# Routing by a matmul, r by two weights, and layer 2's scans moved: a change of several parts to a four-part layer kernel

## The chip, the cores and the metric

The kernel runs on all 8 cores of one Trainium2 chip. Each core works alone on its share, with no exchange between cores. The metric is the device time of the slowest core in microseconds (us). An execution also has the span from its first to its last instruction, which is shorter.

## The reference, cut to what matters

`x` is 4 x 256 x 256 (batch, token, channel). Two layers follow one another; each is a gated scan, a mixer, a second gated scan and a feed-forward part, with a residual sum around each pair:

```python
x = x + attn(cond(x, fside, fside, w, u, cond_512))          # softmax attention, 16 heads
x = x + ffn(cond(x, ...))                                    # 2 of 8 experts, chosen per batch element
x = x + rwkv(cond(x, ...))                                   # 32 heads of 8 channels
x = x + fp8_linear(cond(x, ...))
# cond: forward and backward scans over the tokens
num = nf + nb - ekv + euk * v;  den = df + db - ek + euk
out = sigmoid(r) * num / max(den, 1e-8) * (0.8 + 0.2 * tf)
# ffn: one choice of two experts for the whole sequence
gate, top_idx = top_k(softmax(x0 @ switch_w.T + switch_b), 2)
# rwkv: token mixing with the token before
xx = shift(x) - x;  xr = x + xx * time_maa_r;  r = xr @ Wr.T     # also k, v, g
att = r @ k * w_mat;  y = att @ v + r @ state * wb               # then normalised per head, * silu(g) @ Wo.T
```

## The kernel before, in words

Each core computes one batch element for all of its 256 tokens as far as the second layer's mixing, and from there its own half (`OWN` = 128 tokens, at the offset `own`, read from the word `offset`). Channels lie on the 128 partitions, in two blocks `k` (`NB` = 2), tokens along the free axis. There is no scheduler: the order of the instructions on each engine is written out by hand, and engines wait on named semaphores (`s["z1"]` and so on). `link(ins)` makes an engine wait for its own instruction, `step` and `after` do it later.

- The scans of the four gates depend only on `fside` and are spread over VectorE's queue as filler: layer l (0 to 3 are the four gates), `m` = 1 the denominator, `m` = 0 the numerator, forward and `back`, two blocks each. GpSimd adds up gate 1 and, for the own half, gate 3; VectorE adds up gate 2 (L1043 to L1069) and takes `quotient(l)`.
- First attention: TensorE makes the scores twice (rows for the maxima, columns for the weights), VectorE takes maxima and `max_into_q`, ScalarE the exponentials and, as filler, `decay_mask` rows of `wmask`. The weighted sums with their denominators stand in four banks; ScalarE copies them to `zaug` (L488), `turn` transposes them, VectorE normalises (L1058, L1060), `turn_back` transposes again, and the o projection and a sigmoid give `z1`.
- The router: switch logits from `z1` on TensorE (L726), masked and reduced (L1082, L1084), summed by a `ones` matmul, L1086 reads them; top two, then each partition selects the weights of its two experts (`chosen`, `gather`), `bd1` and `bd2` are block-diagonal copies of them; `zF` is the experts' output, w3 follows (L754), whose sums start before with `again`, `z1` and x.
- RWKV: VectorE computes `zpad` (L1154), its difference with the token before, and mixes r, k, v, g from it (L1149); TensorE projects each; `rm` is r spread over four masked copies (L1176); four score batches (`rwkv_scores`), each masked by `decay_scores` (L1199); a state for the tokens of the other half; `rwkv_out`, variances, and the normalisation `yn`. x2 of the own half is picked by two diagonal matrices (`pick`).
- The tail: the last sigmoid, eight rounding steps to fp8, a small bf16 matmul, and out.

`wvc` is the v weight with the mean over each head's eight channels (`wvm`, L1037, L1038) taken off. `keep_warm(n)` issues n matmuls of zeros. TensorE's queue begins so:

```python
pe.wait_ge(s["still"], 1)
keep_warm(13)
```

## Time and profile before

| | us |
|---|---|
| median of 3 runs | 88.03 (87.8 to 88.11) |
| the profiled execution | 88.17 |
| its spans, 8 cores | 85.5 to 86.1 (core 0: 86.1) |
| busy, page of the profile | TensorE 72.0, VectorE 73.0, ScalarE 48.8, GpSimd 23.5 |

Times in the profile count from a core's first instruction. PE is TensorE's matmuls, DVE is VectorE, ACT ScalarE, POOL GpSimd; DVEq is VectorE's sequencer. The page is of one core, with a span of 85.8 us; the time lines are of core 0 unless another is named. A row of a time line merges equal instructions: its duration runs from the first start to the last end.

### The profile page before, as it was taken

What the parts mean: (1) busy time and instruction counts of PE and PEld (TensorE: products, weight loads), DVE (VectorE), ACT (ScalarE), POOL (GpSimd) and SP (SyncE); (2) the same over time, 40 slices, a digit from 0 to 9 for tenths busy, and PEclk for the clock granted to TensorE, in tenths of its full rate; (3) what the DMA queues carried; (4) which work ended last, traced back from release to release, by engine and by line L of the source; (5) the groups of instructions that cost most, each with busy time, mean ns of one, the idle gap of its engine ahead of it and who ended that gap; (6) DMA issues with size and microseconds to landing.
All of it is one profiled execution on the core that took longest, in us unless ns stands there. A gap on an engine that the chain in (4) does not pass through costs nothing.

```text
span 85.8 us, 1642 instructions; the slowest of 8 cores (85.5 to 86.1 us)
## 1 busy us (share of the span) xinstructions
PE 72.0 (84%) x602; PEld 49.1 (57%) x602; DVE 73.0 (85%) x180; ACT 48.8 (57%) x113; POOL 23.5 (27%) x32
## 2 busy tenths in 40 slices
PE   4965976899999695998998999899999999977210
PEld 2312634684754362566684587674877979866110
DVE  0089999999959999999899689897999999985790
ACT  0555176599999969799596009956013093418300
POOL 7100000000799999700550000000039101920000
PEclk9999999999999999999999999999999999999985
DMA  0659899998980000099998000000000000000001
GB/s 7 181 115 174 218 293 342 315 328 297 303 332 19 0 0 0 8 141 221 206 218 183 15 0 0 0 0 0 0 0 0 8 0 4 0 0 0 0 0 61
DMA packets 2457, 8.56 MB, mean 100 GB/s; under 512 B 402, under 2 KB 1298, under 8 KB 1938
## 3 DMA queue, kind: packets, MB, share of 16 engines
q1 hardware_dynamic: 1872, 6.23, 24.8%
q0 software_dynamic: 288, 2.10, 12.7%
q10 hardware_dynamic: 290, 0.14, 0.6%
q8 instruction: 4, 0.07, 0.3%
q14 instruction: 3, 0.02, 0.1%
HBM read 8.33 MB, written 0.13 MB: 99 GB/s over the span
## 4 chain that ended last, share of the span: by engine, by line
PE 50%; DVE 32%; ACT 7%; DMA 4%; issue 3%; DVEq 1%
PE bank L564 5%; PE bank L797 5%; DMA small<-in_small 4%; PE bank L605 4%; PE bank L558 4%; PE bank L766 4%; PE bank L834 3%; PE bank L773 3%; DVE fwd_even L906 3%; ACT L403 3%; PE bank L571 3%; DVE bwd_even L904 3%; DVE row_max L1006 3%; DVE row_max L998 3%; PE bank L748 2%
## 5 line engine op out<-in xcount | busy, mean ns | idle before, releaser
L409 ACT ACTIVATE wmask<-consts,numbers 128x128 f32<-128x128 f32 x32 | 9.9, 395 | 0.8 <-DVE numbers L977 0.8
L403 ACT ACT_TABLE_LOAD x6 | 7.7, 1283 | 2.4 <-issue 2.3
L571 PE MATMUL bank<-still 128*128 128x512 bf16 x24 | 7.1, 460 | 1.1 <-POOL still L314 1.1
L326 POOL TENSOR_TENSOR eu<-eu,fk 128x512 f32<-128x512 f32 x2 | 2.5, 1272 | 19.6 <-DVE bwd_odd L904 19.6
L558 PE MATMUL bank<-consts_bf 128*128 128x512 bf16 x24 | 6.7, 381 | 1.4 <-DVE q_heads L1013 1.4
L459 ACT ACTIVATE probs<-bank 128x1024 f32<-128x1024 f32 x6 | 5.8, 1023 | 1.4 <-PE bank L564 1.3
L376 POOL TENSOR_TENSOR eu<-eu,fown 128x256 f32<-128x256 f32 x1 | 0.7, 729 | 19.5 <-DVE rest L1176 19.5
L906 DVE TENSOR_TENSOR_SCAN fwd_even<-numbers,seq 128x256 f32<-128x256 f32 x8 | 5.8, 745 | 0.0
L571 PEld LDWEIGHTS bank<-still 128*128 128x128 bf16 x24 | 2.7, 115 | 4.8 <-issue 2.2
L904 DVE TENSOR_TENSOR_SCAN bwd_even<-seq,numbers 128x255 f32<-128x255 f32 x8 | 5.2, 665 | 0.0
L906 DVE TENSOR_TENSOR_SCAN fwd_odd<-numbers,seq 128x256 f32<-128x256 f32 (+1 forms) x8 | 5.2, 675 | 0.0
L904 DVE TENSOR_TENSOR_SCAN bwd_odd<-seq,numbers 128x255 f32<-128x255 f32 (+1 forms) x8 | 5.1, 668 | 0.0
L558 PEld LDWEIGHTS bank<-consts_bf 128*128 128x128 bf16 x24 | 2.2, 97 | 4.7 <-DVE q_heads L1013 2.3
L1199 DVE TENSOR_TENSOR probs<-bank,wmask 128x1024 f32<-128x1024 f32 x4 | 4.8, 1208 | 0.0
L998 DVE TENSOR_REDUCE row_max<-bank 128x4 f32<-128x1024 f32 x4 | 4.8, 1210 | 0.0
L797 PE MATMUL bank<-rest,q_heads 32*128 32x128 f32 x64 | 4.6, 283 | 0.0
L797 PEld LDWEIGHTS bank<-rest,q_heads 32*128 32x128 f32 x64 | 3.9, 186 | 1.0 <-issue 0.7
L605 PE MATMUL bank<-z,weights 128*128 128x256 f32 x16 | 3.9, 386 | 0.2 <-DVE z L971 0.2
L921 DVE TENSOR_SCALAR numbers<-small 128x8 f32<-128x8 f32 x1 | 0.2, 170 | 4.3 <-DMA small<-in_small 4.3
L605 PEld LDWEIGHTS bank<-z,weights 128*128 128x128 f32 x16 | 2.9, 189 | 1.1 <-DVE z L971 0.6
L564 PE MATMUL bank<-k_heads,q_heads 32*128 32x256 f32 (+1 forms) x64 | 3.5, 341 | 0.0
L564 PE MATMUL bank<-q_heads,k_heads 32*128 32x256 f32 (+1 forms) x64 | 3.5, 341 | 0.0
(232 smaller groups left out, 185.2 us busy)
## 6 DMA issues: line engine op xcount, KB each, us to landing
switch<-in_switch SPq DMA_DIRECT2D x1, 2048.0 KB, 15.5
wmask<-in_own POOLq DMA_DIRECT2D x2, 1024.0 KB, 12.0
weights<-in_weights SPq DMA_DIRECT2D x1, 1280.0 KB, 18.3
weights<-in_weights SPq DMA_DIRECT2D x1, 768.0 KB, 7.4
weights<-in_weights SPq DMA_DIRECT2D x1, 512.0 KB, 9.3
consts<-in_consts SPq DMA_DIRECT2D x1, 345.0 KB, 8.5
fk<-in_fside SPq DMA_DIRECT2D x1, 256.0 KB, 3.4
x<-in_x SPq DMA_DIRECT2D x1, 256.0 KB, 3.2
```

The costliest lines, as they stand in the source:

```text
L403: A.add_instruction(mybir.InstLoadActFuncSet(name=nc.get_next_instruction_name(), act_func_set_id=which))
L409: A.activation(wmask[:, h], const("negd"), ACT.Exp, scale=lam[:, h:h + 1]).then_inc(s["wmask"], 1)
L459: A.activation(probs[:, 2 * u + rp], pair(base + 2 * rp)[:].rearrange("p (b n) -> p b n", b=2), ACT.Exp, scale=D0 ** -0.5).then_inc(s["pro ...
L558: mm(four(base + g, n), identb, mask[kind].unsqueeze(1).to_broadcast([P, 512 // n, n]), start=True, stop=False)
L564: last = mm(four(base + g, n)[:, b], left(rows, e, c), right(rows, e, c), start=False, stop=(b == len(blocks) - 1), tile_position=(32 * g, 0))
L571: mm(bk(at), still[:, 0:P], still[:], start=True, stop=True)
L605: last = mm(bk(at)[:, 0:T], mat(name + "0")[:, k, o * P:(o + 1) * P], z0[:, k], start=(k == 0), stop=(k == NB - 1))
L797: last = mm(pair((4, 0)[n % 2])[:, 512 * rr + e * P:512 * rr + (e + 1) * P], kown[rows, kb], rm[rows, kb, e], start=True, stop=True, tile_ ...
L904: return V.tensor_tensor_scan(b, seq[:, m, k, 1:T][:, ::-1], decay.to_broadcast([P, T - 1]), 0.0, ALU.add, ALU.mult)
L906: return V.tensor_tensor_scan(f, decay.to_broadcast([P, T]), seq[:, m, k], 0.0, ALU.mult, ALU.add)
L998: V.reduce_max(wide_max(kb, rp), pair(base + 2 * rp)[:].rearrange("p (g e t) -> p g e t", g=2, e=2), axis=X).then_inc(s["max_done"], 1)
L1199: V.tensor_tensor(masked[:, n].rearrange("p r n -> p (r n)"), pair((4, 0)[n % 2])[:], wmask[:, h:h + 8].rearrange("p h t -> p (h t)"), ALU ...
```

## The change

- Start: TensorE waits for `offset` and loads `own` into a register, ahead of its first warm-up matmul.
- First attention: the scaling of `wvm` goes into `wvc`; ScalarE copies two of the four `zaug` groups, VectorE the other two. Layer 2's last scans come behind the normalisation, its numerator sums into the router, behind `hot` and behind `b2s`. GpSimd's product for layer 2 waits for the switch logits, its clearing of `vm` for the transposes.
- Router: each expert's numbers lie once on the partitions; `hot` sets all but the chosen ones to zero, and a matmul with `place` puts the chosen ones on every partition. The fp8 weights' unpacking (`w16`) comes ahead of the logits, one of gate 3's scans behind them.
- RWKV: ScalarE scales r's weights into two (`mat("r1")` by 1 - maa_r, `wr_back` by maa_r), and TensorE multiplies them with `zpad` at the own tokens and one token back, where a mix was. The warm-up matmuls ahead of it are 2, not 11. The mixes of the other half and of g come behind `rm` and `rdec`. Scores are made in two batches over four row groups. The own half of x2 is read through the register. The token sums go over four, then two and two column groups.
- Tail: the fp8 scale's four steps come behind `yn`.

The diff, cut to its core (eight columns of indent taken off):

```diff
-  "bdm": 8, "iota": E, "negj": 1, "eps": 1}
+  "bdm": 8, "place": P, "iota": 1, "negj": 1, "eps": 1}
...
     pool.wait_ge(s["eukv"], 3)
-    pool.wait_ge(s["rec"], 2)
-    G.tensor_tensor(eu[:, 2, 1], fwds[0][:, 1], rec[:, 2], ALU.mult).then_inc(s["rec_used"], 1)
...
+    pool.wait_ge(s["t_full"], NB)
     G.memset(vm[:].rearrange("p g e c -> p (g e c)"), 0.0).then_inc(s["vm_cleared"], 1)
+    pool.wait_ge(s["rec"], 2)
+    pool.wait_ge(s["lg_full"], 1)
+    G.tensor_tensor(eu[:, 2, 1], fwds[0][:, 1], rec[:, 2], ALU.mult).then_inc(s["rec_used"], 1)
...
-    for n in range(len(GROUPS)):
+    for n in (0, 2):
         act.wait_ge(s["av_full"], n + 1)
         A.activation(zaug[:, n], bk(n)[:, 0:T], ACT.Copy).then_inc(s["zaug"], 1)
...
-    for n in range(2):
-        A.activation(pick[:, n], ident, ACT.Identity, scale=col(FIRST_COL + n), bias=0.0).then_inc(s["pick"], 1)
     act.wait_ge(s["in_w8"], 16)
     A.activation(w16[:], w8[:].bitcast(I8), ACT.Copy).then_inc(s["w16"], 1)
+    act.wait_ge(s["in_rwkv"], 16)
+    link(A.activation(keep_r, col(MAA_COL["r"], NB), ACT.Copy, scale=-1.0, bias=1.0))
+    for k in range(NB):
+        link(A.activation(wr_back[:, k], mat("r1")[:, k], ACT.Identity, scale=col(MAA_COL["r"] + k), bias=0.0))
+        A.activation(mat("r1")[:, k], mat("r1")[:, k], ACT.Identity, scale=keep_r[:, k:k + 1],
+                     bias=0.0).then_inc(s["wr"], 1)
...
-    A.activation(flat(kown[:]), bk(1)[:, 0:M], ACT.Copy).then_inc(s["kown"], 1)
+    A.activation(flat(kown[:]), bk(6)[:, 0:M], ACT.Copy).then_inc(s["kown"], 1)
     act.wait_ge(s["v1_full"], 1)
-    A.activation(vsb[:], bk(2)[:, 0:C], ACT.Copy).then_inc(s["v1_out"], 1)
     act.wait_ge(s["vm_cleared"], 1)
-    A.activation(vm_blocks, bk(2)[:, C:2 * C].rearrange("p (g e c) -> p g e c", g=8, e=GH),
+    A.activation(vm_blocks, bk(2)[:, 0:C].rearrange("p (g e c) -> p g e c", g=8, e=GH),
                  ACT.Copy).then_inc(s["vm"], 1)
+    act.wait_ge(s["v1_full"], 2)
+    A.activation(vsb[:], bk(3)[:, 0:C], ACT.Copy).then_inc(s["v1_out"], 1)
...
+    pe.wait_ge(s["in_offset"], 16)
+    own = pe.value_load(offset[0:1, 0:1], min_val=0, max_val=OWN)
     pe.wait_ge(s["still"], 1)
     keep_warm(13)
...
-        pe.wait_ge(s["zaug"], (3, 4)[kb])
+        pe.wait_ge(s[("zaug", "zaug_odd")[kb]], 2)
...
+        if o == 0:
+            pe.wait_ge(s["in_expert"], 16)
+            pe.wait_ge(s["hot"], 1)
+            pe.wait_ge(s["in_consts"], 16)
+            mm(bk(1)[:, 64:64 + TOPK * EB], const("place"), hot[:].rearrange("p k c -> p (k c)"), start=True,
+               stop=True).then_inc(s["chosen_full"], 1)
...
-    keep_warm(11, 4)
-    pe.wait_ge(s["mixr"], NB)
-    channels(0, "r1", lambda k: mixr[:, k]).then_inc(s["r1_full"], 1)
+    keep_warm(2, 4)
+    for k in range(NB):
+        pe.wait_ge(s["wr"], k + 1)
+        pe.wait_ge(s["z2"], k + 1)
+        for o in range(NB):
+            for n, w in enumerate((mat("r1"), wr_back)):
+                last = mm(bk(o)[:, 0:OWN], w[:, k, o * P:(o + 1) * P], zpad[:, k, bass.ds(own + 1 - n, OWN)],
+                          start=(k == 0 and n == 0), stop=(k == NB - 1 and n == 1))
+    last.then_inc(s["r1_full"], 1)
     pe.wait_ge(s["mixk"], 1)
-    channels(1, "k1", lambda k: mixk[:, k, OWN:T]).then_inc(s["k1_full"], 1)
-    def rwkv_scores(n):
-        kb, rp = divmod(n, 2)
-        if n >= 2:
-            pe.wait_ge(s["masked"], n - 1)
+    channels(6, "k1", lambda k: mixk[:, k, OWN:T]).then_inc(s["k1_full"], 1)
+    def rwkv_scores(kb):
+        pe.wait_ge(s["rm"], kb + 1)
+        if kb == 0:
+            pe.wait_ge(s["kown"], 1)
+            pe.wait_ge(s["gel"], 4)
+            pe.wait_ge(s["rdec"], 1)
         else:
-            pe.wait_ge(s["kown"], 1)
-            pe.wait_ge(s["rm"], 2)
-            if n == 0:
-                pe.wait_ge(s["gel"], 4)
-            else:
-                pe.wait_ge(s["rdec"], 1)
+            pe.wait_ge(s["masked"], 2)
         for e in range(GH):
-            for rr in range(2):
-                rows = slice(32 * (2 * rp + rr), 32 * (2 * rp + rr) + 32)
-                last = mm(pair((4, 0)[n % 2])[:, 512 * rr + e * P:512 * rr + (e + 1) * P], kown[rows, kb],
-                          rm[rows, kb, e], start=True, stop=True,
-                          tile_position=(32 * (2 * rp + rr), 0))
-        last.then_inc(s["score_full"], 1)
+            for g in range(RG):
+                rows = slice(32 * g, 32 * g + 32)
+                last = mm(pair((4, 0)[g // 2])[:, 512 * (g % 2) + e * P:512 * (g % 2) + (e + 1) * P],
+                          kown[rows, kb], rm[rows, kb, e], start=True, stop=True, tile_position=(32 * g, 0))
+                if e == GH - 1 and g % 2 == 1:
+                    last.then_inc(s["score_full"], 1)
...
-    tokens(2, wvc[:], mixv, range(TB)).then_inc(s["v1_full"], 1)
+    tokens(2, wvc[:], mixv, 1).then_inc(s["v1_full"], 1)
     rwkv_scores(0)
     pe.wait_ge(s["mixk"], 2)
-    tokens(3, mat("k1"), mixk, [0]).then_inc(s["kT_full"], 1)
-    rwkv_scores(1)
+    tokens(6, mat("k1"), mixk, 0).then_inc(s["kT_full"], 1)
+    pe.wait_ge(s["mixv"], 2)
+    tokens(3, wvc[:], mixv, 0).then_inc(s["v1_full"], 1)
...
-    rwkv_scores(2)
-    def rwkv_out(kb):
-        dst = bk(3 - kb)[:, 0:OWN]
+    rwkv_scores(1)
+    def from_state(kb):
         pe.wait_ge(s["state"], 1)
         pe.wait_ge(s["rdec"], 1)
-        mm(dst, state[:, kb], rdec[:, kb], start=True, stop=False)
+        mm(bk(3 - kb)[:, 0:OWN], state[:, kb], rdec[:, kb], start=True, stop=False)
         pe.wait_ge(s["vm"], 1)
-        for rp in range(2):
...
+    def from_tokens(kb, groups):
+        pe.wait_ge(s["masked"], 2 * kb + groups[-1] // 2 + 1)
+        for e in range(GH):
+            for g in groups:
+                last = mm(bk(3 - kb)[32 * g:32 * g + 32, 0:OWN], vm[:, 4 * kb + g, e],
+                          masked[:, 2 * kb + g // 2, g % 2, e * P:(e + 1) * P],
+                          start=False, stop=(e == GH - 1), tile_position=(0, 32 * g))
+        return last
...
-    rwkv_out(0)
-    rwkv_scores(3)
+    from_state(0)
+    from_tokens(0, range(RG)).then_inc(s["y_full"], 1)
+    mm(bk(OUT_BANK[0])[:, 0:OWN], ident, x2[:, 0, bass.ds(own, OWN)], start=True, stop=False)
+    from_state(1)
+    from_tokens(1, (0, 1))
     variance(0)
-    pe.wait_ge(s["pick"], 2)
+    from_tokens(1, (2, 3)).then_inc(s["y_full"], 1)
+    variance(1)
     pe.wait_ge(s["gate_terms"], 1)
-    for o in range(NB):
-        for n in range(2):
-            mm(bk(OUT_BANK[o])[:, 0:OWN], pick[:, n], x2[:, o, n * OWN:(n + 1) * OWN], start=(n == 0),
-               stop=False)
-    rwkv_out(1)
-    variance(1)
+    mm(bk(OUT_BANK[1])[:, 0:OWN], ident, x2[:, 1, bass.ds(own, OWN)], start=True, stop=False)
...
     dve.wait_ge(s["in_rwkv"], 16)
-    link(V.reduce_sum(wvm[:], mat("v1").rearrange("p k (h c) -> p (k h) c", c=D1), axis=X))
-    wvm_ready = step(V.tensor_scalar(wvm[:], wvm[:], 1.0 / D1, None, ALU.mult))
+    wvm_ready = step(V.reduce_sum(wvm[:], mat("v1").rearrange("p k (h c) -> p (k h) c", c=D1), axis=X))
...
-    after(step(scans(2, 0, True)))
-    def quotient(l):
+    for n in (1, 3):
+        dve.wait_ge(s["av_full"], n + 1)
+        V.tensor_copy(zaug[:, n], bk(n)[:, 0:T]).then_inc(s["zaug_odd"], 1)
+    def quotient(l, k):
         dve.wait_ge(s["rec_used"], l)
-        V.scalar_tensor_tensor(ratio[:, l], eu[:, l, 1], 2.0, eu[:, l, 0], ALU.subtract,
+        V.scalar_tensor_tensor(ratio[:, l, k], eu[:, l, 1, k], 2.0, eu[:, l, 0, k], ALU.subtract,
                                ALU.mult).then_inc(s["ratio"], 1)
+    def num_times(k):
+        return step(V.tensor_tensor(eu[:, 2, 0, k], eu[:, 2, 0, k], rec[:, 2, k], ALU.mult))
...
-    quotient(1)
-    link(V.tensor_tensor(fwds[0][:, 0], fwds[0][:, 0], bwds[0][:, 0], ALU.add))
-    dve.wait_ge(s["eukv"], 3)
-    link(V.tensor_tensor(eu[:, 2, 0], eu[:, 2, 0], fwds[0][:, 0], ALU.add))
-    dve.wait_ge(s["rec"], 2)
-    num2 = step(V.tensor_tensor(eu[:, 2, 0], eu[:, 2, 0], rec[:, 2], ALU.mult))
+    for k in range(NB):
+        quotient(1, k)
+    num_back = step(scans(2, 0, True))
     dve.wait_ge(s["num_sum1"], 1)
     dve.wait_ge(s["den_max1"], 1)
-    dve.wait_ge(s["ratio"], 1)
+    dve.wait_ge(s["ratio"], NB)
...
+    dve.wait_ge(s["w16"], 1)
+    link(V.tensor_scalar(w16[:].bitcast(U16), w16[:].bitcast(U16), 0x017F, 7, ALU.bitwise_and,
+                         ALU.logical_shift_left))
+    V.tensor_scalar(wbf[:].rearrange("p k o -> p (k o)"), w16[:].bitcast(F16), 256.0, None,
+                    ALU.mult).then_inc(s["wbf"], 1)
...
+    scan(3, 0, False, 0)
...
+    V.tensor_scalar(below[:], top[:], top[:, 0:1], None, ALU.subtract).then_inc(s["below"], 1)
     link(V.max_index(topi[:], top[:], logit[:]))
     link(V.tensor_copy(topf[:], topi[:]))
     dve.wait_ge(s["in_expert"], 16)
-
...
+    V.scalar_tensor_tensor(hot[:], inner(topf[:, 0:TOPK], EB), const("iota"), outer(expert[:], TOPK),
+                           ALU.is_equal, ALU.mult).then_inc(s["hot"], 1)
+    after(num_back)
+    both = step(V.tensor_tensor(fwds[0][:, 0], fwds[0][:, 0], bwds[0][:, 0], ALU.add))
+    dve.wait_ge(s["chosen_full"], 1)
     for k in range(TOPK):
-        last = V.tensor_tensor(bd[:, 0, k].rearrange("p (h c) -> p h c", h=8), outer(ew[:, k, 0:DH], 8),
+        last = V.tensor_tensor(bd[:, 0, k].rearrange("p (h c) -> p h c", h=8), outer(chosen[:, k, 0:DH], 8),
                                inner(const("bdm"), DH), ALU.mult)
     last.then_inc(s["bd1"], 1)
+    V.tensor_copy(ew[:], chosen).then_inc(s["ew"], 1)
...
-    g = step(V.reciprocal(gate[:], sgn[:]))
...
+    link(V.reciprocal(gate[:], sgn[:]))
+    link(V.tensor_tensor(gate[:], gate[:], sgp[:], ALU.mult))
+    link(V.reduce_sum(gsum[:, 0:1], gate[:], axis=X))
     link(V.reciprocal(gsum[:, 1:2], gsum[:, 0:1]))
     link(V.tensor_scalar(gate[:], gate[:], gsum[:, 1:2], None, ALU.mult))
-    after(e)
+    dve.wait_ge(s["ew"], 1)
...
+    after(both)
+    dve.wait_ge(s["eukv"], 3)
+    link(V.tensor_tensor(eu[:, 2, 0], eu[:, 2, 0], fwds[0][:, 0], ALU.add))
+    dve.wait_ge(s["rec"], 2)
+    num_times(0)
+    num2 = num_times(1)
     after(wvm_ready)
-    V.tensor_tensor(wvc[:].rearrange("p k (h c) -> p (k h) c", c=D1),
-                    mat("v1").rearrange("p k (h c) -> p (k h) c", c=D1), inner(wvm[:], D1),
-                    ALU.subtract).then_inc(s["wvc"], 1)
+    V.scalar_tensor_tensor(wvc[:].rearrange("p k (h c) -> p (k h) c", c=D1), inner(wvm[:], D1), -1.0 / D1,
+                           mat("v1").rearrange("p k (h c) -> p (k h) c", c=D1), ALU.mult,
+                           ALU.add).then_inc(s["wvc"], 1)
...
-        z2 = step(V.scalar_tensor_tensor(zpad[:, k, 1:T + 1], sig[:, 2, k], gain, ratio[:, 2, k], ALU.mult,
-                                         ALU.mult))
-    after(z2)
+        V.scalar_tensor_tensor(zpad[:, k, 1:T + 1], sig[:, 2, k], gain, ratio[:, 2, k], ALU.mult,
+                               ALU.mult).then_inc(s["z2"], 1)
+    dve.wait_ge(s["z2"], NB)
     link(V.tensor_tensor(diff[:, :, OWN:T], zpad[:, :, bass.ds(own, OWN)], zpad[:, :, bass.ds(own + 1, OWN)],
                          ALU.subtract))
-    for k in range(NB):
-        mix(mixr[:, k], "r", zpad[:, k, bass.ds(own + 1, OWN)], diff[:, k, OWN:T], k).then_inc(s["mixr"], 1)
+    def mix_own(dst, name):
+        for k in range(NB):
+            last = mix(dst[:, k], name, zpad[:, k, bass.ds(own + 1, OWN)], diff[:, k, OWN:T], k)
+        return last
+    def mix_front(dst, name):
+        for k in range(NB):
+            last = mix(dst[:, k, 0:OWN], name, zpad[:, k, 1:OWN + 1], diff[:, k, 0:OWN], k)
+        return last
+    mix_own(mixk[:, :, OWN:T], "k").then_inc(s["mixk"], 1)
     front = step(V.tensor_tensor(diff[:, :, 0:OWN], zpad[:, :, 0:OWN], zpad[:, :, 1:OWN + 1], ALU.subtract))
-    for k in range(NB):
...
+    mix_own(mixv[:, :, OWN:T], "v").then_inc(s["mixv"], 1)
...
-        V.tensor_tensor(rm[:, k], outer(bk(0)[:, k * OWN:(k + 1) * OWN], GH), inner(col(QUAD_COL, GH), OWN),
+        V.tensor_tensor(rm[:, k], outer(bk(k)[:, 0:OWN], GH), inner(col(QUAD_COL, GH), OWN),
                         ALU.mult).then_inc(s["rm"], 1)
     dve.wait_ge(s["decay_rows"], 1)
-    V.tensor_tensor(flat(rdec[:]), bk(0)[:, 0:M], wp[:].rearrange("p k t -> p (k t)"),
+    V.tensor_tensor(rdec[:], pair(0)[:].rearrange("p (k n) -> p k n", k=NB)[:, :, 0:OWN], wp[:],
                     ALU.mult).then_inc(s["rdec"], 1)
-    for k in range(NB):
...
+    after(front)
+    mix_front(mixk, "k").then_inc(s["mixk"], 1)
+    mix_front(mixv, "v").then_inc(s["mixv"], 1)
+    mix_own(mixg, "g").then_inc(s["mixg"], 1)
...
                     ALU.mult).then_inc(s["kdec"], 1)
-    scan(3, 0, False, 0)
     decay_scores(1)
     scan(3, 0, False, 1)
+    scan(3, 0, True, 0)
...
-    scan(3, 0, True, 0)
+    scan(3, 0, True, 1).then_inc(s["scan_done"], 1)
     decay_scores(2)
-    scan(3, 0, True, 1).then_inc(s["scan_done"], 1)
+    decay_scores(3)
...
-    decay_scores(3)
...
-        if k == 0:
-            dve.wait_ge(s["w16"], 1)
-            link(V.tensor_scalar(w16[:].bitcast(U16), w16[:].bitcast(U16), 0x017F, 7, ALU.bitwise_and,
-                                 ALU.logical_shift_left))
-            V.tensor_scalar(wbf[:].rearrange("p k o -> p (k o)"), w16[:].bitcast(F16), 256.0, None,
-                            ALU.mult).then_inc(s["wbf"], 1)
+    dve.wait_ge(s["in_iscale"], 16)
+    link(V.tensor_copy(iscale, iscale_bf[:]))
+    V.tensor_scalar(oscale, iscale, col(WS_COL), None, ALU.mult)
+    link(V.reciprocal(rscale, iscale))
+    link(V.tensor_scalar(rscale, rscale, gain, None, ALU.mult))
     dve.wait_ge(s["rec_used"], 3)
     V.scalar_tensor_tensor(rat3[:], own_euk[:], 2.0, own_eukv[:], ALU.subtract,
```

## Rows read from the trace of the kernel before

**Rows 1.** Page of the profile: shares of the chain that ended last, by engine.

```profile
PE 50%; DVE 32%; ACT 7%; DMA 4%; issue 3%; DVEq 1%
```

**Rows 2.** Time line of TensorE, core 0: start us, us, what [idle before it].

```profile
1.09 5.16 PE L571 MATMUL bank<-still 128*128 128x512 bf16 x13 [1.09 <-POOL still L314]
...
16.60 3.29 PE L605 MATMUL bank<-z,weights 128*128 128x256 f32 x14 [0.22 <-DVE z L971]
```

**Rows 3.** Time line of VectorE at the start, core 0.

```profile
4.55 0.17 DVE L921 TENSOR_SCALAR numbers<-small 128x8 f32<-128x8 f32 x1 [4.55 <-DMA small<-in_small]
...
11.85 0.40 DVE L949 SCALAR_TENSOR_TENSOR den<-bank,sig 128x256 f32<-128x256 f32 x1
```

**Rows 4.** Line 1026, core 0: durations in ns, then first and last start.

```profile
L1026 DVEq TENSOR_LOAD <-offset x1: 556/556/556, 22.1 to 22.1; - x1
L1026 DVEq FUSED_REGOPS  x1: 228/228/228, 22.7 to 22.7; - x1
```

**Rows 5.** Time line of TensorE at the start, core 4, then core 3.

```profile
1.09 4.30 PE L571 MATMUL bank<-still 128*128 128x512 bf16 x13 [1.09 <-POOL still L314]
...
1.09 5.73 PE L571 MATMUL bank<-still 128*128 128x512 bf16 x13 [1.09 <-POOL still L314]
```

**Rows 6.** Time line of first attention, core 0.

```profile
31.80 1.27 POOL L347 TENSOR_TENSOR eu<-eu,rec 128x512 f32<-128x512 f32 x1
31.84 1.28 DVE L1038 TENSOR_SCALAR wvm<-wvm 128x64 f32<-128x64 f32 x1
...
33.49 1.27 ACT L409 ACTIVATE wmask<-consts,numbers 128x128 f32<-128x128 f32 x4
...
35.31 4.01 ACT L459 ACTIVATE probs<-bank 128x1024 f32<-128x1024 f32 x4 [0.54 <-PE bank L564]
```

**Rows 7.** Chain that ended last, in order of time, core 0.

```profile
39.52 0.94 ACT zaug L488 x3
...
44.97 0.39 ACT sig L497
```

**Rows 8.** Time line between attention and router, core 0.

```profile
45.23 0.69 DVE L1069 TENSOR_TENSOR eu<-eu,rec 128x512 f32<-128x512 f32 x1
```

**Rows 9.** Page of the profile, costliest groups: busy us, mean ns | idle before.

```profile
L906 DVE TENSOR_TENSOR_SCAN fwd_odd<-numbers,seq 128x256 f32<-128x256 f32 (+1 forms) x8 | 5.2, 675 | 0.0
```

**Rows 10.** Time line of VectorE in the router, core 0.

```profile
49.74 0.17 DVE L1086 TENSOR_TENSOR logit<-bank,small 128x8 f32<-128x8 f32 x1 [0.48 <-PE bank L733]
...
53.86 0.62 DVE L1128 SCALAR_TENSOR_TENSOR bd<-ew,gate,consts 128x128 f32<-128x128 f32 x2
...
55.77 0.48 DVE L1141 TENSOR_SCALAR rec<-bank,b2s 128x256 f32<-128x256 f32 x1 [0.31 <-PE bank L748]
```

**Rows 11.** Time line of VectorE in RWKV, core 0.

```profile
58.51 0.88 DVE L1154 SCALAR_TENSOR_TENSOR k_heads<-sig,numbers,ratio 128x256 f32<-128x256 f32 x2 [0.41 <-ACT sig L518]
...
60.90 2.18 DVE L1149 SCALAR_TENSOR_TENSOR zaug<-probs,small,k_heads 128x128 f32<-128x128 f32 x8
63.00 1.28 DVE L1176 TENSOR_TENSOR rest<-bank,small 128x512 f32<-128x512 f32 x2
...
64.53 0.98 DVE L1149 SCALAR_TENSOR_TENSOR probs<-probs,small,k_heads 128x128 f32<-128x128 f32 x2
...
66.18 1.22 DVE L1199 TENSOR_TENSOR probs<-bank,wmask 128x1024 f32<-128x1024 f32 x1
...
73.66 1.22 DVE L1199 TENSOR_TENSOR probs<-bank,wmask 128x1024 f32<-128x1024 f32 x1
```

**Rows 12.** Time line of GpSimd, core 0.

```profile
64.56 0.80 POOL L379 TENSOR_TENSOR fwd_odd<-fwd_odd,bwd_odd 128x256 f32<-128x256 f32 x1
```

**Rows 13.** Time line of TensorE: four row groups, then two.

```profile
36.14 1.17 PE L564 MATMUL bank<-q_heads,k_heads 32*128 32x128 f32 x32
...
69.31 1.16 PE L797 MATMUL bank<-rest,q_heads 32*128 32x128 f32 x16
```

**Rows 14.** Time line of VectorE near the end, core 0.

```profile
80.35 0.62 DVE L1249 SCALAR_TENSOR_TENSOR zT<-sig,numbers 128x128 f32<-128x128 f32 x2 [0.64 <-ACT sig L546]
```

More of the change, by code:

```diff
@@ L1165, in _ @@
-            after(front)
-            for k in range(NB):
-                mix(mixv[:, k, OWN:T], "v", zpad[:, k, bass.ds(own + 1, OWN)], diff[:, k, OWN:T], k)
-                last = mix(mixv[:, k, 0:OWN], "v", zpad[:, k, 1:OWN + 1], diff[:, k, 0:OWN], k)
-            last.then_inc(s["mixv"], 1)
-            for k in range(NB):
-                last = mix(mixk[:, k, 0:OWN], "k", zpad[:, k, 1:OWN + 1], diff[:, k, 0:OWN], k)
-            last.then_inc(s["mixk"], 1)
+            def mix_own(dst, name):
+                for k in range(NB):
+                    last = mix(dst[:, k], name, zpad[:, k, bass.ds(own + 1, OWN)], diff[:, k, OWN:T], k)
+                return last
```

71 lines of the change are left out of this document (17 added, 54 removed).

## The prediction

> **What bounds the kernel now.** I read the page first: most of the span lies on a chain that changes hands between TensorE and VectorE, and the rest of it is mostly ScalarE [rows 1]. DMA ends no wait after the first loads. So I followed the chain in order of time and then the time line of each engine, stage by stage, asking each time which wait ends last. The profiled execution took 88.17 us with a span of 86.1 us on its slowest core, core 0; all times below are core 0's before, and the sum is a shift in that execution. It lies 0.14 us above the median of the three runs, 88.03 us, so the forecast is that median plus the shift. 0.3% (0.26 us) is about what can be told from no change.
>
> **The start.** Before, TensorE's 13 warm-up matmuls begin at 1.09 us and take 5.16 us; everything real comes after [rows 2]. The changed kernel puts a wait for `offset` and a register load ahead of them. `offset` is the third DMA on ScalarE's queue; the first, `small`, is waited for until 4.55 us [rows 3], so `offset` hardly lands before. VectorE's load of the same word takes 0.56 and 0.23 us of its sequencer [rows 4]. The warm-ups thus start at about 4.55 + 0.79 = 5.35 us instead of 1.09. Queued behind them are the sums of layer 0's denominators. The burst ends at 5.35 + 5.16 = 10.5, and twelve matmuls of 256 columns (11 steps of 0.224, from 14 in 3.29 us [rows 2], and 0.38 for the last) bring the second sum to 13.3 less the overlap of burst and sums, 0.15: 13.2. `den_max(1)`, which waits for it, ran at 11.85 [rows 3], and VectorE has no idle time from there to the first projection: +1.35 us. The burst is 4.30 us on core 4 and 5.73 on core 3 [rows 5], which gives +0.5 and +1.9; the slowest of eight cores counts, so I take +1.5. Bounds: 0 (free load and the shortest burst: 4.55 + 4.15 + 2.84 = 11.5, before 11.85), and +4 if the sums' own matmuls run at half pace too (twelve more steps of 0.224 on top of 1.9 is 4.6, less some that have warmed). The larger `consts` (512 more bytes a partition) delays ScalarE's first masks, which have idle time before and behind them: 0.
>
> **First attention.** L1038 scales 64 columns in 1.28 us, because it starts beside GpSimd's L347 and ends with it [rows 6]; it stands ahead of `max_into_q(1)` on the chain. It goes (the factor moves into `wvc`). The next exponentials could start 1.28 earlier, but ScalarE is at its masks until 33.49 + 1.27 = 34.76, against 35.31 now: -0.55. Each of the four `zaug` copies is then half on VectorE: `turn(0)` waited for three copies, 0.94 us [rows 7], now for two, the second of which must wait for its matmuls: -0.15 (0 to -0.3). VectorE pays with two copies, where it would otherwise wait for the same turn.
>
> **Sigmoid to z1.** The first sigmoid ends at 44.97 + 0.39 = 45.36 [rows 7], and VectorE is at L1069 until 45.9 [rows 8]. Layer 2's numerator sums leave this place; its last two scans come in, 1.2 us at 0.60 from start to start (twice 0.675, less the overlap) [rows 9], and with two quotients of 0.4 they end as the sigmoid does: -0.45. The router's logits come 1.15 us earlier.
>
> **Router.** Added ahead of the logits' read: the two `w16` steps, in VectorE's idle time; and one scan, 0.6 us, in 0.48 us of idle [rows 10]. The GpSimd product that is moved to `lg_full` (as long as L347, 1.27 us) runs just then, and the scan reads two SBUF operands as L1149 does (below), so I add 0.3: logits -0.75. From logits to `bd2`, 53.86 - 49.74 = 4.12 before, four selects (L1096) and two reductions (L1100) go, half of them laid between the gates' small steps; one small select, the `place` matmul, `both` (0.6) that covers it, and a copy come: I put it at 3.4, no more than 4.1 and no less than 2.7. Behind `bd2` the numerator sum (0.69 as L1069, and its wait: 0.72) and the products (0.68) now stand ahead of `wvc` and `zF`: +1.40. Together +0.7, of which 0.31 us of idle before L1141 is free [rows 10]. `zF(0)`, and with it w3 and the next gate, comes only 0.75 - 0.7 + 0.31, about 0.4 us earlier. TensorE's `place` matmul waits for `hot` with four matmuls and the identity behind it (1.35 us); it then starts h about 0.5 earlier than before, so it is covered. Bounds of this part: 0 to -1.1.
>
> **RWKV.** z2 to `rm` is 58.51 to 63.00, most of it mixes at 0.263 (8 in 2.18 us, the last of them 0.34) [rows 11]. Two for r vanish into the weights, and four more (front halves) move behind `rm`: 6 x 0.263 = 1.6. r itself is sixteen matmuls from the first z2 half, 0.13 apart, so ready at 60.8, just ahead. `rm` starts at 63.00 - 0.4 - 1.6 = 61.0. Between `rm` and the first masked scores there were 3.18 us with two mixes (0.98) and the scale's four steps (0.67), which leave; six mixes come. Undisturbed they are 1.6 and the scores start at 61.0 + 3.18 - 0.98 - 0.67 + 1.6 = 64.1, 2.05 earlier than 66.18. But two mixes took 0.98 instead of 0.263 + 0.34 = 0.61 when GpSimd's L379 ran [rows 11, 12], and GpSimd's three sums follow `rm(1)` as before, so until 65.1. About one mix gets through between two of them; three are left at the end: scores start at 65.8, -0.4. I take this, as the same pair of lines shows it. To the last masked scores it was 73.66 - 66.18 = 7.48; less one scan (0.6) and the gate terms, now behind (1.02), 5.86: they start at 71.7, -2.0. TensorE is no bound there: scores over four row groups are 32 matmuls in 1.17 us, where two groups gave 16 in 1.16 [rows 13], so four batches of 1.1 us become two. The wait for `state` covers the token sums. The second output's first half is done before the last mask: -0.3. ScalarE's last table load follows the squares of k = 1 as before. The scale's four steps, now behind `yn`, are 0.7 us in the 0.64 us that VectorE stood idle before L1249 [rows 14]: +0.1.
>
> **Sum:** -2.0 - 0.3 + 0.1 = -2.2 from the stages (the earlier gains are in the -0.4), +1.5 at the start: -0.7 us. That is 87.5 us in the profiled execution and 87.3 us as a median.
>
> **Rivals.** (a) The mixes are not held up by GpSimd: all six pass and the rest follows, -1.6 more, 85.7 us. For it: L379 may be the one that waits; against it, 0.98. The Trainium skill (SBUF — State Buffer, Who interferes with whom) says that whichever of the two starts first holds the shared pair for its whole instruction; by strict turns the mixes would lose, as I assumed. (b) The register load is hidden: `offset` lands with `small`'s first bytes and the bursts are short, start +0.3, 86.1 us. For it: core 4's burst; against it, 4.55 us. (c) Slower: the start costs more than the stages give, from +2.2 us on. TensorE now stands idle until 5.35, its clock rises from the lower of its two levels (1.2 GHz; core 3's 512-column matmuls lie (5.73 - 0.6) / 12 = 0.43 apart) only after the burst, and some of layer 0's sums run at that level: six slow ones of twelve add 1.3 to the 1.9 of core 3's burst, so +3.2 at the start, +1.0 in all, 89.0 us. For it: core 3's burst of 5.73, all at the low level. Against it: other cores rose inside the burst. The Trainium skill (TensorE: Matmul & The Clock Gate, Part 1: The HAM clock gate) says the throttled state is the default and activity releases it; by that rule an idle start simply moves the whole warm-up and can spill into real work. (d) The RWKV reordering only exchanges waits (token sums or the k = 0 chain on ScalarE end last): stages -1.5, 88.0 us.
>
> **Chances.** Forecast 0.48 (own range 86.5 to 88.1), (a) 0.17, (b) 0.12, (c) 0.16, (d) 0.07. Faster by over 0.3%: all of (a) and (b) and 0.38 of the forecast, 0.67. Same: 0.07 of the forecast and 0.05 of (d), 0.12. Slower: (c) and the rest, 0.21. The range from 85.6 to 88.7 leaves out half of (a) and half of (c).
>
> **What would show it.** Right: warm-ups starting near 5.3 us and `den_max(1)` near 13.2; L1013's second half right behind the reduction; `turn(0)` after two copies; zF(0) limited by VectorE, not by e; mixes of 0.5 us and more beside GpSimd's sums; masked scores back to back at the end. Wrong: a wait of TensorE for `hot` that delays h, a VectorE wait for `state` or `score_full`, a lower granted clock after 55 us, or `den_max(1)` at its old place.

## The result and the profile after

The changed kernel takes 87.38 us (median of 6 runs, 86.99 to 87.48) against 87.94 us for the kernel before (6 runs, 87.79 to 88.11): a ratio of 0.992, with a 95% interval from 0.989 to 0.995. So it is faster by 0.6 us. Its profiled execution, the slowest of the six, took 87.48 us; the slowest span, on core 7, is 85.7 us, where the slowest before was core 0's, 86.1. In a few executions the cores of one die run at a lower granted clock and the time is some per cent longer; all medians here leave those out.

The page's shares of the chain after the change, to be laid beside [rows 1]: TensorE gave up 8 points, VectorE and ScalarE took 2 each, and "issue" doubled.

```profile
PE 42%; DVE 34%; ACT 9%; issue 6%; DMA 3%; ACTq 1%; DVEq 1%
```

The chain of waits of core 7 after the change, its start (start us, us, what). The warm-ups, which ran from 1.09 before [rows 2], are now a link of the chain:

```profile
1.64 2.60 DMA offset<-in_offset
4.23 0.89 issue
5.12 5.72 PE bank L580 x13
10.85 0.63 PE bank L591 x2
...
13.67 0.42 DVE den L965
```

The word lands at 4.23, the register load costs 0.89 us of TensorE's queue, the burst 5.72 (the longest kind of [rows 5]), and the sums stand behind it. `den_max(1)` (L965 here) runs at 13.67, where [rows 3] had 11.85: +1.82. These are the slowest cores of the two executions; over all eight cores the mean of this start went from 11.48 to 13.27, +1.79.

VectorE's time line of core 7 after the change gives the rest; the rows that answer to them stand in [rows 10], [rows 11] and [rows 14] and below the table:

```profile
42.28 0.26 DVE L1078 RECIPROCAL rden<-bank 128x16 f32<-128x16 f32 x1 [0.27 <-PE bank L666]
...
46.50 0.88 DVE L1092 SCALAR_TENSOR_TENSOR z<-sig,numbers,ratio 128x256 f32<-128x256 f32 x2 [0.91 <-ACT sig L501]
...
49.93 1.13 DVE L922 TENSOR_TENSOR_SCAN fwd_odd<-numbers,seq 128x256 f32 x1
50.98 0.13 DVE L1109 TENSOR_TENSOR logit<-bank,small 128x8 f32<-128x8 f32 x1
...
54.44 0.61 DVE L1138 SCALAR_TENSOR_TENSOR bd<-ew,gate,consts 128x128 f32<-128x128 f32 x2
...
57.35 0.48 DVE L1157 TENSOR_SCALAR rec<-bank,b2s 128x256 f32<-128x256 f32 x1
...
60.10 0.88 DVE L1171 SCALAR_TENSOR_TENSOR k_heads<-sig,numbers,ratio 128x256 f32<-128x256 f32 x2 [0.35 <-ACT sig L526]
...
63.00 1.28 DVE L1193 TENSOR_TENSOR rest<-bank,small 128x512 f32<-128x512 f32 x2
...
67.25 1.21 DVE L1211 TENSOR_TENSOR probs<-bank,wmask 128x1024 f32<-128x1024 f32 x1
...
71.99 2.33 DVE L1211 TENSOR_TENSOR probs<-bank,wmask 128x1024 f32<-128x1024 f32 x2
...
77.86 0.29 DVE L1240 TENSOR_TENSOR eu<-eu 128x128 f32<-128x128 f32 x1 [0.84 <-ACT eu L549]
...
79.95 0.61 DVE L1258 SCALAR_TENSOR_TENSOR zT<-sig,numbers 128x128 f32<-128x128 f32 x2
```

ScalarE's first exponentials of the second half, core 7 after, answer to those of [rows 6]:

```profile
36.51 3.86 ACT L463 ACTIVATE probs<-bank 128x1024 f32<-128x1024 f32 x4
```

Subtracting the start's 1.82 from each shift leaves what the stages gave. (The last masked scores are the second of the pair at 71.99: 73.11.)

| event | before | after | shift | stages alone | predicted |
|---|---|---|---|---|---|
| z1 [rows 8] | 45.84 | 46.50 | +0.66 | -1.16 | -1.15 |
| logits [rows 10] | 49.74 | 50.98 | +1.24 | -0.58 | -0.75 |
| `zF(0)` [rows 10] | 55.77 | 57.35 | +1.58 | -0.24 | -0.4 |
| z2 [rows 11] | 58.51 | 60.10 | +1.59 | -0.23 | -0.4 |
| `rm` [rows 11] | 63.00 | 63.00 | 0 | -1.82 | -2.0 |
| first masked scores [rows 11] | 66.18 | 67.25 | +1.07 | -0.75 | -0.4 |
| last masked scores [rows 11] | 73.66 | 73.11 | -0.55 | -2.37 | -2.0 |
| tail [rows 14] | 80.35 | 79.95 | -0.40 | -2.22 | -2.2 |

Three rows of VectorE before, core 0, complete the comparison: the reciprocals of first attention, z1, and the last row that waits for ScalarE ahead of the tail (L1240 after the change).

```profile
41.27 0.26 DVE L1058 RECIPROCAL rden<-bank 128x16 f32<-128x16 f32 x1 [0.42 <-PE bank L655]
...
45.84 0.87 DVE L1075 SCALAR_TENSOR_TENSOR z<-sig,numbers,ratio 128x256 f32<-128x256 f32 x2
...
78.49 0.29 DVE L1230 TENSOR_TENSOR eu<-eu 128x128 f32<-128x128 f32 x1 [1.13 <-ACT eu L540]
```

The scan at 49.93 after the change runs beside this product of GpSimd, until 50.52:

```profile
49.25 1.27 POOL L376 TENSOR_TENSOR eu<-fwd_even,rec 128x512 f32<-128x512 f32 x1 [5.45 <-PE bank L737]
```

The six mixes between `rm` and the first masked scores show GpSimd's hand. VectorE's and GpSimd's time lines in short windows, core 7, then all mixes (L1166) of the core in ns (min/median/max):

```profile
64.53 0.99 DVE L1166 SCALAR_TENSOR_TENSOR zaug<-probs,small,k_heads 128x128 f32<-128x128 f32 x2
64.57 0.80 POOL L383 TENSOR_TENSOR fwd_odd<-fwd_odd,bwd_odd 128x256 f32<-128x256 f32 x1
...
64.78 0.73 DVE L1166 SCALAR_TENSOR_TENSOR zaug<-probs,small,k_heads 128x128 f32<-128x128 f32 x1
65.45 0.72 POOL L384 TENSOR_TENSOR eu<-eu,fwd_odd 128x256 f32<-128x256 f32 x1
...
66.24 0.56 DVE L1166 SCALAR_TENSOR_TENSOR zaug<-probs,small,k_heads 128x128 f32<-128x128 f32 x1
66.26 0.85 POOL L385 TENSOR_SCALAR eu<-eu 128x256 f32<-128x256 f32 x1
...
66.72 0.60 DVE L1166 SCALAR_TENSOR_TENSOR probs<-probs,small,k_heads 128x128 f32<-128x128 f32 x2
...
L1166 DVE SCALAR_TENSOR_TENSOR zaug<-probs,small,k_heads x8: 345/350/878, 61.6 to 66.2; 128x128 f32<-128x128 f32 x8
```

The mix of 64.78 ends at 65.51, 0.14 us after L383 (64.57 + 0.80 = 65.37). While the two-input sums run, one mix gets through for each; the longest, 0.878 us, is the third mix, beside L384, and each of the eight cores has one of 0.875 to 0.879. L385 has one input: the fourth mix, which starts 0.02 us ahead of it, still takes 0.56, and the last two, which start behind it, their normal 0.34 each.

### The profile page after: what moved, and what is told of

It is laid out like the page before. It is cut to its first block, busy times and chain, and to the rows that moved or that the text cites. A ratio compares the mean times of both kernels' runs of the same rounds, so it can differ in the third digit from the quotient of the medians.

```text
span 85.6 us, 1648 instructions; the slowest of 8 cores (84.3 to 85.7 us)
## 1 busy us (share of the span) xinstructions
PE 68.8 (80%) x598; PEld 47.8 (56%) x599; DVE 71.7 (84%) x178; ACT 49.9 (58%) x114; POOL 24.0 (28%) x32
## 4 chain that ended last, share of the span: by engine, by line
PE 42%; DVE 34%; ACT 9%; issue 6%; DMA 3%; ACTq 1%; DVEq 1%
PE bank L580 7%; ACT probs L463 4%; PE bank L573 4%; PE bank L616 4%; DVE zaug L1166 4%; DMA offset<-in_offset 3%; DVE row_max L1022 3%; PE bank L567 3%; PE bank L851 2%; PE bank L720 2%; PE bank L649 2%; PE bank L688 2%; PE bank L737 2%; DVE fwd_odd L922 2%; PE bank L771 2%
## 5 line engine op out<-in xcount | busy, mean ns | idle before, releaser
L580 PE MATMUL bank<-still 128*128 128x512 bf16 x14 | 6.1, 612 | 5.2 <-DMA offset<-in_offset 5.2
L580 PEld LDWEIGHTS bank<-still 128*128 128x128 bf16 x15 | 2.0, 139 | 8.3 <-issue 8.2
L922 DVE TENSOR_TENSOR_SCAN fwd_even<-numbers,seq 128x256 f32<-128x256 f32 x8 | 6.4, 821 | 0.0
L1166 DVE SCALAR_TENSOR_TENSOR zaug<-probs,small,k_heads 128x128 f32<-128x128 f32 x8 | 3.5, 489 | 0.0
L440 ACT ACTIVATE rec<-den 128x256 f32<-128x256 f32 x2 | 0.8, 417 | 4.2 <-DVE den L965 4.2
```

The source lines that it names most:

```text
L580: mm(bk(at), still[:, 0:P], still[:], start=True, stop=True)
L922: return V.tensor_tensor_scan(f, decay.to_broadcast([P, T]), seq[:, m, k], 0.0, ALU.mult, ALU.add)
L1166: return V.scalar_tensor_tensor(dst, dz, col(MAA_COL[name] + k), z, ALU.mult, ALU.add)
```

## Experiments

One table for all, by the number of its heading. The second column is each kernel's median in us, the third its ratio to the kernel before, run on the same chip, with a 95% interval; the fourth is the mean span of the eight cores, the fifth the time of an execution less its longest span, both as medians. On the first chip (experiments 1 to 4) the kernel before took 88.05 us with a mean span of 85.75, on the second (5 to 8) 88.01 and 85.75, on the third (9 to 12) 88.28 and 85.79; around its longest span lie 1.96, 1.89 and 1.94 us.

| | us | ratio | mean span | around the span |
|---|---|---|---|---|
| changed kernel | 87.38 | 0.992 (0.989 to 0.995) | 84.84 | 1.78 |
| 1 load late | 85.60 | 0.971 (0.968 to 0.974) | 83.46 | 1.78 |
| 2 before, load early | 90.03 | 1.024 (1.018 to 1.029) | 87.21 | 1.88 |
| 3 GpSimd late | 86.45 | 0.980 (0.976 to 0.984) | 83.72 | 1.95 |
| 4 before, fold alone | 88.30 | 1.001 (0.999 to 1.004) | 85.07 | 2.93 |
| 5 four warm-ups | 85.91 | 0.975 (0.973 to 0.977) | 83.53 | 1.81 |
| 6 = 1 and 3 | 85.33 | 0.969 (0.967 to 0.971) | 82.49 | 2.38 |
| 7 = 1, fold undone | 86.27 | 0.980 (0.978 to 0.982) | 84.11 | 1.80 |
| 8 = 1, mixes first | 86.01 | 0.978 (0.976 to 0.980) | 83.39 | 1.79 |
| 9 = 1, scan early | 85.22 | 0.969 (0.963 to 0.975) | 83.04 | 1.87 |
| 10 = 1, 3, scan early | 84.62 | 0.958 (0.955 to 0.962) | 82.03 | 2.27 |
| 11 = 1, sums back | 86.14 | 0.977 (0.973 to 0.980) | 84.16 | 1.78 |
| 12 = 1, copies on ScalarE | 85.59 | 0.971 (0.966 to 0.976) | 83.49 | 1.83 |

**1. The register load behind the warm-ups, and 2. the load alone, in the kernel before.**

```diff
-    pe.wait_ge(s["in_offset"], 16)
-    own = pe.value_load(offset[0:1, 0:1], min_val=0, max_val=OWN)
     pe.wait_ge(s["still"], 1)
     keep_warm(13)
+    pe.wait_ge(s["in_offset"], 16)
+    own = pe.value_load(offset[0:1, 0:1], min_val=0, max_val=OWN)
```

(Experiment 2 puts the two lines ahead in the kernel before.)

> The changed kernel, with TensorE's wait for offset and its register load behind the 13 warm-up matmuls instead of ahead of them. Theory: the start costs the changed kernel 2.1 us (core 7: den_max(1) at 13.67 instead of 11.59) and nothing later gives it back, so the time falls from 87.4 to about 85.3 us, den_max(1) is back near 11.6 to 11.9, and the warm-ups start at 1.09. Rival: a kernel that starts earlier runs into another wait (the DMA of the accumulated own masks, or the first masks on ScalarE), and gains under 1 us, 86.4 us or more.

> The kernel before, with the wait for offset and a register load ahead of the warm-ups, its value used by nothing. Theory: the start alone costs 1.5 to 2.1 us, 89.4 to 90.0 us. Rival: the kernel before has slack behind the start that the changed one lost, so it costs under 0.8 us, below 88.7 us.

Time lines of experiment 1, core 1: TensorE's burst, then the second half of `den_max(1)` on VectorE.

```profile
1.09 4.92 PE L580 MATMUL bank<-still 128*128 128x512 bf16 x13 [1.09 <-POOL still L316]
...
11.26 0.40 DVE L965 SCALAR_TENSOR_TENSOR den<-bank,sig 128x256 f32<-128x256 f32 x1
```

And of experiment 2, core 5, the same two:

```profile
5.22 5.60 PE L571 MATMUL bank<-still 128*128 128x512 bf16 x13 [5.22 <-DMA offset<-in_offset]
...
13.45 0.43 DVE L951 SCALAR_TENSOR_TENSOR den<-bank,sig 128x256 f32<-128x256 f32 x1 [0.20 <-PE bank L586]
```

Taken away, the early load gives 1.8 us back (1.4 in the mean span); added alone, it costs 2.0 (1.5 in the mean span). Both theories held in their mechanism; experiment 1 came 0.3 us short of its 85.3. The order of these two lines costs more than any other part that was measured alone, and behind the burst the load costs nothing that the time shows. With 88.05 against 85.60, everything else is worth 2.4 us.

**3. GpSimd's own-token product and its three sums wait for the gate's mixes.**

```diff
-    pool.wait_ge(s["rm"], 1)
+    pool.wait_ge(s["mixg"], 1)
```

> The changed kernel, with GpSimd's product and three sums of the last gate waiting for the last mix (mixg) instead of the first rm. Theory: VectorE's six mixes behind rm take 1.6 us instead of the 2.8 they take beside GpSimd, the first masked scores start 1.1 us earlier after rm, and the time falls by 0.8 to 1.1 us to 86.3 to 86.6. Rival: the first scores then wait for TensorE or the sums disturb the scans behind them, and the time stays within 0.3 us of 87.4.

Core 0 of experiment 3: `rm` and four of the mixes on VectorE's time line, the first masked scores, GpSimd's first sum, the next scan, and all mixes that write `zaug` in ns.

```profile
62.15 1.28 DVE L1193 TENSOR_TENSOR rest<-bank,small 128x512 f32<-128x512 f32 x2
...
63.67 1.13 DVE L1166 SCALAR_TENSOR_TENSOR zaug<-probs,small,k_heads 128x128 f32<-128x128 f32 x4
...
65.25 1.22 DVE L1211 TENSOR_TENSOR probs<-bank,wmask 128x1024 f32<-128x1024 f32 x1
...
66.21 0.63 POOL L383 TENSOR_TENSOR fwd_odd<-fwd_odd,bwd_odd 128x256 f32<-128x256 f32 x1
...
67.84 0.84 DVE L922 TENSOR_TENSOR_SCAN fwd_odd<-numbers,seq 128x256 f32 x1
...
L1166 DVE SCALAR_TENSOR_TENSOR zaug<-probs,small,k_heads x8: 341/344/352, 60.8 to 64.5; 128x128 f32<-128x128 f32 x8
```

No mix is longer than 0.352 us now, four take 1.13 where they took 2.27 (64.53 to 66.80), and from `rm` to the first masked scores it is 65.25 - 62.15 = 3.10 us instead of 4.25. The time falls by 0.9 us, as the theory had it. GpSimd's first sum, 2.5 us later counted from `rm` (66.21 - 62.15 against 64.57 - 63.00), does not slow the masked scores: these read one input from PSUM and keep their 1.22 us. Not all is free: the scan behind them, which runs with GpSimd's L385, takes 0.84 us (0.84 to 0.86 on the eight cores) for the 0.68 that it had.

**4. In the kernel before, only the 1/D1 step moved into `wvc`, and 7. the same step put back beside experiment 1.**

```diff
-    link(V.reduce_sum(wvm[:], ...))
-    wvm_ready = step(V.tensor_scalar(wvm[:], wvm[:], 1.0 / D1, None, ALU.mult))
+    wvm_ready = step(V.reduce_sum(wvm[:], ...))
```

(The subtraction that makes `wvc` changes with it, to the form with -1.0 / D1 that the diff of the change shows; experiment 7 puts both back.)

> The kernel before, with one part of the change: the factor 1/8 of wvm moved into wvc, so that the small scaling beside GpSimd's product is gone. Theory: -0.55 to -0.6 us (the exponentials start when ScalarE's masks end), 87.4 us. Rival: it is 1.28 us of VectorE on the chain, so the gain is over 1 us, 86.9 us or less; or the scans behind take the stall over and nothing is gained.

> The version with the late register load, with the 1/D1 step of wvm put back in first attention ahead of the second reduction for the exponentials. Theory (the step held by GpSimd's product was worth 0.55 to 0.65 us there, and what hid it when it alone was taken out of the kernel before is not on the chain but around the span): the spans 0.6 longer than without it and the time 86.2 us. Rival (the step is worth nothing measured, as when it alone was taken out of the kernel before): 85.6 to 85.8 us.

In experiment 4 the time did not move, but the spans did, by 85.75 - 85.07 = 0.68 us, and what lies around the span grew from a median of 1.96 us to 2.93 (2.5 to 3.3 in its 12 runs). So the time alone speaks for the second half of its rival, and the spans for the theory. Experiment 7 answers it: 0.65 us in the mean span and 0.7 in the time, with 1.8 us around it, as its theory had it. Its VectorE and GpSimd time lines, core 5, show the step held until L349 is over:

```profile
31.68 1.29 DVE L1054 TENSOR_SCALAR wvm<-wvm 128x64 f32<-128x64 f32 x1
...
31.65 1.27 POOL L349 TENSOR_TENSOR eu<-eu,rec 128x512 f32<-128x512 f32 x1
```

The step is worth 0.65 us, close to the prediction's 0.55. What added 1 us outside the spans in experiment 4 stays open: the trace ends where the span does. Experiments 6 and 10 have 0.4 to 0.6 us of the same.

**5. Four warm-up matmuls for 13, the load still ahead** (`keep_warm(4)`).

> The changed kernel with 4 warm-up matmuls in place of 13, the wait for offset and the register load still ahead of them. Theory (the 2.1 us at the start are a late burst plus the sums behind it, one after the other): the 4 matmuls at the lower level, 0.43 apart, end at 5.12 + 1.9 = 7.0; the first sums' operands are there at 7.2; the twelve sum matmuls then run partly at the lower level (0.43 apart in place of 0.215): den_max(1)'s first half at about 12.3 in place of 13.67, so about -1.3 us, 86.1. Rival (c) of the prediction, carried over (with a late and short warm-up the clock stays low into the layer's sums and projections): den_max(1) at 13.7 or later and no gain, 87.4 or more.

TensorE's time line, core 2, and VectorE's `den_max(1)`:

```profile
5.27 1.88 PE L580 MATMUL bank<-still 128*128 128x512 bf16 x4 [5.27 <-DMA offset<-in_offset]
...
8.03 1.06 PE L595 MATMUL bank<-bwd_even,consts 128*128 128x256 f32 x2
...
11.30 0.59 PE L595 MATMUL bank<-bwd_even,consts 128*128 128x256 f32 x2
...
11.93 0.42 DVE L965 SCALAR_TENSOR_TENSOR den<-bank,sig 128x256 f32<-128x256 f32 x1 [0.28 <-PE bank L595]
```

The sums do run slowly at first (a pair takes 1.06 us at 8.03 and 0.59 at 11.30), which is what rival (c) feared, and it costs little: over the eight cores `den_max(1)` runs at 11.29 to 12.05, where the changed kernel had 12.15 to 13.67, and the time is 1.5 us less, 85.91, only 0.3 above experiment 1. Here TensorE's pace rose on real work as it does on zeros. (The granted clock of the profile reads 1.00 in these slow stretches too, on core 2 here and on core 7 of the changed kernel; the half pace is read from the distance of the matmuls.)

**6. Experiments 1 and 3 together.**

> The changed kernel with both mends together: the register load behind the warm-ups, and GpSimd's own-token product and three sums waiting for the gate's mixes. Theory (two separate places on one chain): -1.8 and -0.9 add up, 84.7 us. Rival (the later sums of GpSimd are covered only while the start is late, or one mend takes the other's slack): 85.2 us or more.

The spans nearly add up: 84.84 - 82.49 = 2.35 us, against 1.38 + 1.12. The time falls by 2.05 us only; what lies around the span is 0.6 us more. Both expectations are half met: hardly any slack is shared, but 84.7 was not reached.

**8. The four front mixes back ahead of `rm`, with experiment 1.**

```diff
     mix_own(mixv[:, :, OWN:T], "v").then_inc(s["mixv"], 1)
+    after(front)
+    mix_front(mixk, "k").then_inc(s["mixk"], 1)
+    mix_front(mixv, "v").then_inc(s["mixv"], 1)
...
-    after(front)
-    mix_front(mixk, "k").then_inc(s["mixk"], 1)
-    mix_front(mixv, "v").then_inc(s["mixv"], 1)
```

> The version with the late register load, with the four mixes of the front halves of k and v back ahead of rm. Theory (VectorE is the bound from z2 to rm, and mixes are cheap, 0.26 us each, ahead of rm and dear behind it, beside GpSimd's sums, which start with rm): rm 1.05 later, GpSimd's sums with it; behind rm only the two gate mixes remain, so first masked scores 1.05 later less the 2.27 that four mixes took beside GpSimd, less what the two gate mixes now lose (0.6 to 1.1 in place of 0.6): about 0.6 to 1.1 EARLIER, 84.6 to 85.1 us. Rival (the reordering of the change gives its gain because the scores come earlier): rm's 1.05 us come through to the masked scores and the end, 86.5 us.

VectorE, core 1, in experiment 8, and then the same events on core 1 in experiment 1:

```profile
57.54 0.88 DVE L1171 SCALAR_TENSOR_TENSOR k_heads<-sig,numbers,ratio 128x256 f32<-128x256 f32 x2 [0.36 <-ACT sig L526]
...
61.50 1.28 DVE L1196 TENSOR_TENSOR rest<-bank,small 128x512 f32<-128x512 f32 x2
...
63.03 0.99 DVE L1166 SCALAR_TENSOR_TENSOR probs<-probs,small,k_heads 128x128 f32<-128x128 f32 x2
64.45 1.23 DVE L1211 TENSOR_TENSOR probs<-bank,wmask 128x1024 f32<-128x1024 f32 x1 [0.44 <-PE bank L815]
```

```profile
57.65 0.88 DVE L1171 SCALAR_TENSOR_TENSOR k_heads<-sig,numbers,ratio 128x256 f32<-128x256 f32 x2 [0.36 <-ACT sig L526]
...
60.56 1.28 DVE L1193 TENSOR_TENSOR rest<-bank,small 128x512 f32<-128x512 f32 x2
...
64.80 1.21 DVE L1211 TENSOR_TENSOR probs<-bank,wmask 128x1024 f32<-128x1024 f32 x1
```

`rm` is 1.05 us later from z2 (61.50 - 57.54 = 3.96, against 60.56 - 57.65 = 2.91 in experiment 1), but the first masked scores come 0.24 earlier (6.91 against 7.15), because only two mixes stand beside GpSimd's sums and now TensorE's scores end last. Neither expectation held: the mean span is the same (83.39 and 83.46), the longest 0.2 us longer, the time 0.4 to 0.6 us more, for which the trace shows no place. So for VectorE moving four mixes behind `rm` was close to an exchange while GpSimd's sums lie there. Rival (d) had said that of the whole reordering and for other reasons, token sums or ScalarE's chain ending last, which no row here shows.

**9. The scan of layer 3 ahead of z1, with experiment 1, and 10. with 1 and 3.**

```diff
     dve.wait_ge(s["ratio"], NB)
+    dve.wait_ge(s["own_padded"], 1)
+    scan(3, 0, False, 0)
...
-    scan(3, 0, False, 0)
     dve.wait_ge(s["logit_full"], 1)
```

> The version with the late register load, with the one scan of layer 3 that stands between the router's small reduction and the logits' read moved ahead of z1, into VectorE's 0.91 us wait for the first sigmoid. Theory (that scan is held up by GpSimd's product, 1.13 us in place of 0.68, and is longer than the 0.48 us in which it should hide): logits 0.5 earlier, z1 unmoved, all later steps 0.5 earlier: 85.1 us. Rival (what follows the logits waits for something else, or z1 is late by the scan): 85.6 us or more.

> The changed kernel with three mends: late register load, GpSimd's own-token sums behind the gate's mixes, the scan of layer 3 ahead of z1. Theory: the spans 0.5 shorter than with the first two mends and the time with them, 84.8 us. Rival (the scan is worth nothing, as above): 85.3 us.

VectorE in experiment 9, core 1:

```profile
42.89 0.66 DVE L922 TENSOR_TENSOR_SCAN fwd_odd<-numbers,seq 128x256 f32 x1
...
43.76 0.88 DVE L1094 SCALAR_TENSOR_TENSOR z<-sig,numbers,ratio 128x256 f32<-128x256 f32 x2 [0.21 <-ACT sig L501]
...
47.85 0.17 DVE L1110 TENSOR_TENSOR logit<-bank,small 128x8 f32<-128x8 f32 x1 [0.48 <-PE bank L744]
```

The scan takes 0.66 us in the wait of z1, of which 0.21 us is left, and 1.13 where it was; from z1 to the logits it is 47.85 - 43.76 = 4.09 us, 48.53 - 44.07 = 4.46 in experiment 1 on the same core. The mean span falls by 0.42; the time falls by 0.2 to 0.4 us, by the ratios or the medians, but the intervals overlap. Experiment 10 shows it better: beside experiment 6 the mean span is 0.46 us shorter, as its theory had it, and the intervals stay apart. It is the fastest kernel of all: 84.62 us, 3% under the changed one.

**11. Layer 2's numerator sum and products back ahead of z1, and 12. all four `zaug` copies on ScalarE, each with experiment 1.**

```diff
     num_back = step(scans(2, 0, True))
+    after(num_back)
+    both = step(V.tensor_tensor(fwds[0][:, 0], fwds[0][:, 0], bwds[0][:, 0], ALU.add))
+    ...
+    num_times(0)
+    num2 = num_times(1)
```

(The same lines leave their places behind `hot` and behind `b2s`. In experiment 12 the loop of ScalarE's copies runs over all four groups, and VectorE's two go.)

> The version with the late register load, with layer 2's numerator sum and products back ahead of z1, behind the two scans. Theory (prediction: moving them gains 0.45 and more at z1 and costs 1.4 behind the logits): z1 and the logits about 1.1 later (2.0 us of work less the 0.91 us wait for the sigmoid), 1.4 us less between the logits and zF, so zF 0.3 earlier: 85.3 us. Rival (the early logits are what the change gains by: gate, place matmul and experts start with them): zF 0.5 to 1 later, 86.2 us or more.

> The version with the late register load, with all four copies of first attention's sums out of PSUM back on ScalarE. Theory (the prediction's -0.15): the reciprocals of the denominators 0.15 to 0.2 later, 85.8 us. Rival (z1 waits for ScalarE, whose two copies fewer are then worth the 0.8 us they take): z1 and all behind it 0.4 to 0.8 later, 86.1 to 86.4 us.

VectorE in experiment 11, core 1:

```profile
51.77 0.49 DVE L1130 TENSOR_TENSOR bd<-bank,consts 128x128 f32<-128x128 f32 x2 [0.55 <-PE bank L755]
...
55.78 0.48 DVE L1157 TENSOR_SCALAR rec<-bank,b2s 128x256 f32<-128x256 f32 x1 [0.78 <-PE bank L765]
```

In experiment 11 the work no longer covers the `place` matmul (0.55 us idle) nor the experts (0.78), and `zF(0)` comes 0.9 us later, 0.65 of it beyond a start that is 0.23 later. (In experiment 1, core 1, `zF(0)` runs at 54.90.) The time is 0.5 us more: the rival held. In experiment 12 the reciprocals are 0.13 us later (39.97 against 39.84, core 1) and the spans the same; it can't be told from experiment 1.

## Why the prediction was right, point by point

- **Start.** Its mechanism held, and its size was short in the profiled execution: +1.82, not +1.5. (That execution is the slowest of six, its mean span 85.34 us where their median is 84.84; by experiment 1's mean spans the load costs 1.4.) The load and its wait cost what was worked out (5.12 against 5.35), and the twelve sums too (2.8 us). Missed was the term of the burst: core 7 took 5.72 us, the end of its range, where 5.16 had been raised only in part for the slowest of eight cores. It wasn't core 7 alone: seven cores took 5.58 to 5.73 (core 2 took 4.83), where before six of eight had stayed under 5.2. Rival (b), the hidden load, is refuted by the 0.89 us of "issue" and by experiments 1 and 2. Rival (c) didn't come. In experiment 5 the late, short warm-up leaves the first sums at half pace; the Trainium skill (TensorE: Matmul & The Clock Gate, Part 1: The HAM clock gate), by which the throttled state is the default, agrees with these rows. In the changed kernel nearly all of the slow stretch fell on the burst.
- **First attention.** The exponentials behind the masks begin at 36.51 against 35.31: 0.62 earlier than the start's shift alone, forecast 0.55; experiment 7 measures it as 0.65 to 0.7. The copies: 0.19 by the reciprocals (1.01 - 1.20), forecast 0.15, 0.1 by experiment 12.
- **Sigmoid to z1.** -0.35 (forecast -0.45). Two scans end well ahead of the sigmoid, and VectorE waits 0.91 us for it: ScalarE, not VectorE, bounds z1 now. Experiment 9 put a scan there at no cost to z1.
- **Router.** The scan was mis-sized: 0.3 us of hold was assumed, 1.13 - 0.66 = 0.47 measured, and the logits came 0.58 early, not 0.75. From the logits to `bd2` 3.46 us (forecast 3.4, before 4.12), from `bd2` to `zF(0)` 1.0 more than before (forecast 1.09).
- **RWKV.** z2 to `rm` gave 1.59 us (forecast 1.6). Six mixes cost 67.25 - 64.53 = 2.72 us, 1.1 more than their undisturbed 1.6; the forecast lost 1.7 there. The assumption of strict turns was right in kind for the two-input sums, and wrong for L385, behind whose start two mixes run at full pace. That is 0.6 of the 1.7 us that rival (a) would have saved. Experiment 3 shows the rest: with no GpSimd beside them all mixes pass, and 0.9 us comes out at the end. The Trainium skill (SBUF — State Buffer, Who interferes with whom) says that a VectorE instruction with two SBUF inputs contends with a GpSimd instruction that reads SBUF, over a pair of ports that is an exclusive lock; the mix that ends 0.14 us after L383 agrees. The two mixes of 0.34 us beside L385, which reads SBUF as well, don't, and there the measurement decides.
- **End of RWKV and tail.** The last two masked scores lie back to back, and the stretch from the first to the last gave 1.62 us, as forecast (1.6). From there to the tail 6.69 us became 6.84: 0.15 lost where 0.2 was to be gained. The second L1240, which waits for ScalarE as its counterpart did before, comes 4.75 us after the last masked scores for 4.83 (0.08 of the 0.3 that were forecast), and from it to the tail, where the scale's four steps now stand, it is 2.09 us for 1.86 (0.23 later, where 0.1 was forecast). So the last masked scores were better than forecast by 0.37, and the tail worse by 0.35.
- **Sum.** -2.22 from the stages was forecast as -2.2: two errors of about 0.35 cancel, which is luck. With the start, the span moved by -0.4 and the profiled execution by -0.69, because what lies around the span was 1.78 us in place of 2.07; by that third, lucky term the forecast of 87.3 stands so close to 87.38. r's weights, the two score batches and the `place` matmul were never taken out alone: what they gave is read from the time lines, not from a run.

## What to carry to other kernels

A wait and a register load at the head of TensorE's queue delay everything queued behind them, warm-ups included: put them behind the warm-ups, where they cost nothing here, and if they must stand first, try a shorter warm-up (4 for 13 gave 1.5 us here, as real work warms too). When GpSimd runs sums of two SBUF inputs beside VectorE's instructions of the same kind, try holding them until VectorE is at work on PSUM (0.9 us here). Fill a wait of VectorE by the time line (0.91 us before z1), not the gap next to where the instruction happened to be (0.48 us for a scan of 0.68).

## What the runs showed that was not expected

- The time around the span isn't constant: 1.8 to 2.0 us in the median of most kernels here, but 2.5 to 3.3 in all 12 runs of experiment 4, whose spans were 0.7 us shorter than those of the kernel before. Single runs of others have it too (2.8 and 3.1 in two of experiment 2's six, up to 2.6 in the kernel before). The span alone, or the time alone, would have misled. Its cause is open.
- Scans, too, are held by GpSimd's two-input products: 1.13 us against 0.66 for the same scan, on all eight cores of the changed kernel.
- The start's cost varies by core and run with the burst (4.83 us on core 2 after the change, 5.72 on core 7) and with the landing of `offset`: the burst began at 5.12 on core 7 of the changed kernel and at 5.59 on core 7 in experiment 3.
